# Graph-attention phase: tokens transposed by DMA transfers instead of TensorE, normalised three steps ahead

## What was changed

The normalised tokens are split into halves before they are transposed: ScalarE copies the high half, GpSimd subtracts for the low half, and the SP queue transposes both by eight DMA transfers per step into a buffer of two steps. The TensorE transposes, their PSUM bank and the copies and subtractions out of it are gone; the bank goes to a second one for the weighted sums. Normalisation runs three steps ahead instead of two, with a third input buffer, and the loop begins at step -2. On GpSimd `ln` moves ahead of `add_bv`.

```diff
@@ -133 +133 @@ buffers
-        xin = a.sb("x_in", [P, 2, TILES, D], F32)
+        xin = a.sb("x_in", [P, 3, TILES, D], F32)
...
-        zh = a.sb("zT_high", [P, KC, TOK], F16)
-        zl = a.sb("zT_low", [P, KC, TOK], F16)
+        znh = a.sb("z_high", [P, TILES, D], F16)
+        znl = a.sb("z_low", [P, TILES, D], F16)
+        zh = a.sb("zT_high", [P, 2, KC, TOK], F16)
+        zl = a.sb("zT_low", [P, 2, KC, TOK], F16)
...
-        zT_ps = a.ps("zT_ps", [P, TOK])
...
-        o_ps = a.ps("pv_ps", [P, 512])
+        o_ps = [a.ps(f"pv_ps{n}", [P, 512]) for n in range(2)]
...
-        FIRST, LAST = -1, STEPS
+        FIRST, LAST = -2, STEPS
@@ sync
-            sp.dma_start(xin[:, 1], x_v[1]).then_inc(x_in[1], 16)
+            for n in (1, 2):
+                sp.dma_start(xin[:, n], x_v[n]).then_inc(x_in[n], 16)
+
+            def turn(s):
+                reach(sp, proj_done, NP * (s.i - 1))
+                for t in range(TILES):
+                    c = slice(P * t, P * t + P)
+                    sp.wait_ge(zl_done, TILES * s.i + t + 1)
+                    sp.dma_start_transpose(out=zh[:, s.par, :, c], in_=znh[:, t, :]).then_inc(zT_in, 16)
+                    sp.dma_start_transpose(out=zl[:, s.par, :, c], in_=znl[:, t, :]).then_inc(zT_in, 16)
 
             def body(s):
...
-                if 0 <= s.b and ahead.b < STEPS:
-                    sp.wait_ge(z_done, TILES * (s.i + 1))
-                    sp.wait_ge(xres_done, s.i + 1)
-                    sp.dma_start(xin[:, s.par], x_v[ahead.i]).then_inc(x_in[s.par], 16)
...
+                if s.b >= -1 and far.b < STEPS:
+                    sp.wait_ge(z_done, TILES * (s.i + 2))
+                    sp.wait_ge(xres_done, s.i + 2)
+                    sp.dma_start(xin[:, far.i % 3], x_v[far.i]).then_inc(x_in[far.i % 3], 16)
+                if ah.b < STEPS:
+                    turn(ah)
+
+            turn(Step(0, 0))
@@ gpsimd
+            def z_low(s, t):
+                pool.wait_ge(zh_done, TILES * s.i + t + 1)
+                if t == 0:
+                    reach(pool, zT_in, ZT * s.i)
+                g.tensor_tensor(znl[:, t, :], z[:, t, :], znh[:, t, :], ALU.subtract).then_inc(zl_done, 1)
...
-                prev, nx, ah = s.plus(-1), s.plus(1), s.plus(2)
+                prev, nx, ah = s.plus(-1), s.plus(1), s.plus(3)
...
-                if s.b < 0:
+                if s.b == -1:
                     make_mask(nx)
                     add_bv(nx)
...
+                if ah.b < STEPS:
+                    ln(ah)
                 if nx.b >= 1 and nx.b < STEPS:
                     add_bv(nx)
                 if main:
                     subtract(s, 2)
                 if ah.b < STEPS:
-                    ln(ah)
+                    z_low(ah, 0)
+                    z_low(ah, 1)
                 if main:
                     subtract(s, 3)
+                if ah.b < STEPS:
+                    z_low(ah, 2)
+                    z_low(ah, 3)
+                if main:
                     residual(s, 0)
                     residual(s, 1)
 
             pool.wait_ge(const_set, 2)
             ln(Step(0, 0))
+            for t in range(TILES):
+                z_low(Step(0, 0), t)
@@ scalar
-            def zT_high(s, k):
-                act.wait_ge(zT_done, KC * s.i + k + 1)
-                s_.copy(zh[:, k, :], zT_ps[:]).then_inc(zTh_done, 1)
+            def z_high(s, t):
+                act.wait_ge(z_done, TILES * s.i + t + 1)
+                if t == 0:
+                    reach(act, zT_in, ZT * s.i)
+                s_.copy(znh[:, t, :], z[:, t, :]).then_inc(zh_done, 1)
...
                     normalise(ah, 0)
                     normalise(ah, 1)
                     normalise(ah, 2)
+                    z_high(ah, 0)
+                    z_high(ah, 1)
                 if proj:
                     proj_high(nx, 5)
...
                     normalise(ah, 3)
+                    z_high(ah, 2)
+                    z_high(ah, 3)
@@ vector
-            def zT_low(s, k):
-                dve.wait_ge(zTh_done, KC * s.i + k + 1)
-                v.tensor_tensor(zl[:, k, :], zT_ps[:], zh[:, k, :], ALU.subtract).then_inc(zTl_done, 1)
...
-                v.reciprocal(rs[:, t % 2, :], o3[:, :, HD]).then_inc(rs_done, 1)
+                v.reciprocal(rs[:, t % 2, :], o3[t % 2][:, :, HD]).then_inc(rs_done, 1)
@@ tensor
-            def zT(s, k):
-                if k == 0:
-                    pe.wait_ge(z_done, TILES * (s.i + 1))
-                reach(pe, zTl_done, KC * s.i + k)
-                for t in range(TILES):
-                    last = nc.tensor.transpose(zT_ps[:, P * t:P * t + P], z[:, t, P * k:P * k + P], ident[:])
-                last.then_inc(zT_done, 1)
-
             def proj(s, n):
                 reach(pe, projl_done, NP * s.i + n - 1)
+                if n == 0:
+                    pe.wait_ge(zT_in, ZT * (s.i + 1))
...
-                reach(pe, o_done, TILES * s.i + t)
+                reach(pe, o_done, TILES * s.i + t - 1)
...
-                if turn:
-                    zT(nx, 0)
                 if main:
                     scores(s, 0)
                 if tail:
                     pT(prev, 3)
-                if turn:
-                    zT(nx, 1)
-                if tail:
                     pv(prev, 2)
-                if turn:
-                    zT(nx, 2)
                 if main:
                     scores(s, 1)
```

More of the change, by code:

```diff
@@ L170, in gnn_phase @@
         p_ps = a.ps("pT_ps", [P, 2 * 512])
-        o_ps = a.ps("pv_ps", [P, 512])
+        o_ps = [a.ps(f"pv_ps{n}", [P, 512]) for n in range(2)]
         s3 = s_ps[:, 512 - KC * P:512 + KC * P].rearrange("p (j c) -> p j c", j=NJ)
         p3 = p_ps[:, 0:NJ * P].rearrange("p (j c) -> p j c", j=NJ)
-        o3 = o_ps[:, 0:HEADS * VW].rearrange("p (h c) -> p h c", h=HEADS)
+        o3 = [o[:, 0:HEADS * VW].rearrange("p (h c) -> p h c", h=HEADS) for o in o_ps]
         sem = a.sem
@@ L183, in gnn_phase @@
         wh_done, wl_done = sem("wh_done"), sem("wl_done")
-        x_in = [sem("x_in0"), sem("x_in1")]
+        x_in = [sem(f"x_in{n}") for n in range(3)]
         adj_in = sem("adj_in")
@@ L188, in gnn_phase @@
         pool_chain, rstd_done, xres_done = sem("pool_chain"), sem("rstd_done"), sem("xres_done")
-        z_done, zT_done, zTh_done, zTl_done = sem("z_done"), sem("zT_done"), sem("zTh_done"), sem("zTl_done")
+        z_done, zh_done, zl_done, zT_in = sem("z_done"), sem("zh_done"), sem("zl_done"), sem("zT_in")
         proj_done, projh_done, projl_done = sem("proj_done"), sem("projh_done"), sem("projl_done")
@@ L196, in gnn_phase @@
         NP = 2 * KC + TILES
-        FIRST, LAST = -1, STEPS
+        ZT = 16 * 2 * TILES
+        FIRST, LAST = -2, STEPS
         block = ctx.enter_context(nc.Block())
@@ L215, in _ @@
                              adj_v[0]).then_inc(adj_in, 16)
-            sp.dma_start(xin[:, 1], x_v[1]).then_inc(x_in[1], 16)
-            def body(s):
-                ahead, prev = s.plus(2), s.plus(-1)
-                if 0 <= s.b and ahead.b < STEPS:
-                    sp.wait_ge(z_done, TILES * (s.i + 1))
-                    sp.wait_ge(xres_done, s.i + 1)
-                    sp.dma_start(xin[:, s.par], x_v[ahead.i]).then_inc(x_in[s.par], 16)
-                if ahead.b < STEPS:
+            for n in (1, 2):
[7 more added lines that the diff above has]
+                    sp.dma_start_transpose(out=zl[:, s.par, :, c], in_=znl[:, t, :]).then_inc(zT_in, 16)
+            def body(s):
+                ahead, prev, ah, far = s.plus(2), s.plus(-1), s.plus(3), s.plus(4)
+                if s.b >= -1 and ahead.b < STEPS:
                     reach(sp, mask_done, s.i + 2)
@@ L292, in add_bv @@
                 reach(pool, x1_done, TILES * (s.i - 1))
-                g.tensor_tensor(xres[:, s.par], xin[:, s.par], bvrow[:].unsqueeze(1).to_broadcast([P, TILES, D]),
+                g.tensor_tensor(xres[:, s.par], xin[:, s.i % 3], bvrow[:].unsqueeze(1).to_broadcast([P, TILES, D]),
                                 ALU.add).then_inc(xres_done, 1)
             def body(s):
-                prev, nx, ah = s.plus(-1), s.plus(1), s.plus(2)
+                prev, nx, ah = s.plus(-1), s.plus(1), s.plus(3)
                 main, tail = 0 <= s.b < STEPS, prev.b >= 0
-                if s.b < 0:
+                if s.b == -1:
                     make_mask(nx)
@@ L337, in normalise @@
                     act.wait_ge(rstd_done, s.i + 1)
-                    reach(act, zT_done, KC * s.i)
-                s_.activation(z[:, t, :], xin[:, s.par, t, :], ACT.Identity, bias=nmr[:, t:t + 1],
+                    reach(act, zl_done, TILES * s.i)
+                s_.activation(z[:, t, :], xin[:, s.i % 3, t, :], ACT.Identity, bias=nmr[:, t:t + 1],
                               scale=rstd[:, t:t + 1]).then_inc(z_done, 1)
-            def zT_high(s, k):
-                act.wait_ge(zT_done, KC * s.i + k + 1)
-                s_.copy(zh[:, k, :], zT_ps[:]).then_inc(zTh_done, 1)
```

(53 more changed lines are left out.)

## The program it belongs to

```python
x = x + gnn(layernorm(x), adj)      # phase 1, the only one that the diff touches
x = x + ffn(layernorm(x))           # phases 2 (attention and mix) and 3 (MLP)

def gnn(z, adj, ...):               # 128 graphs, 64 nodes, D = 384, 12 heads of 32
    q, k, v = z @ Wq + bq, z @ Wk + bk, z @ Wv + bv
    scores = q @ k.T / sqrt(32) + beta * adj
    scores = where(adj > 0, scores, -9e15)
    return softmax(scores) @ v
```

## Where the time went without the edit

| | |
|---|---|
| time, median of 3 runs | 1947.14 us (1946.41 to 1954.31) |
| profiled execution: its own time | 1950.85 us |
| profiled execution: span | 1949.1 us |
| mean granted TensorE clock | 0.967 |
| PE busy | 1800.0 us (92%) |
| DVE busy | 1218.0 us (62%) |
| ACT busy | 770.6 us (40%) |
| POOL busy | 409.5 us (21%) |

### Its profile

How to read it: one execution, slowest core, us unless ns; L and a number is a source line. 1 busy time by engine, 2 the same in 40 slices (tenths; PEclk the granted TensorE clock), 3 DMA queues, 4 the chain that set the end, 5 groups by cost and what they waited for, 6 DMA issues and landing times. The chain is left out here.

```text
span 1949.1 us, 50920 instructions
## 1 busy us (share of the span) xinstructions
PE 1800.0 (92%) x21934; PEld 1092.3 (56%) x21934; DVE 1218.0 (62%) x2547; ACT 770.6 (40%) x1258; POOL 409.5 (21%) x473
## 2 busy tenths in 40 slices
PE   5999999999946899999999958999999999999999
PEld 2666666666633566666666635555555555555554
DVE  5777777777746767666676637555555555555554
ACT  3454555545324545454545414323222222222221
POOL 3566656565431000010101000000000000000000
PEclk9999999999858999999999987999999999999999
DMA  3112121211140112121211024222222222222210
GB/s 106 57 43 76 46 73 46 73 61 42 36 140 17 34 37 64 34 66 34 66 34 50 18 90 125 65 66 68 69 67 69 67 68 77 81 67 65 65 33 33
DMA packets 142058, 118.29 MB, mean 61 GB/s; under 512 B 78883, under 2 KB 141350, under 8 KB 141862
## 3 DMA queue, kind: packets, MB, share of 16 engines
q1 hardware_dynamic: 141862, 115.40, 19.4%
HBM read 65.04 MB, written 37.75 MB: 53 GB/s over the span
## 5 line engine op out<-in xcount | busy, mean ns | idle before, releaser
L898 ACT ACTIVATE mlp_act<-mlp_u_ps,mlp_u_bias,mlp_u_scale 128x512 f32<-128x512 f32 x192 | 149.3, 777 | 500.7 <-PE mlp_u_ps L1075 500.7
L977 DVE TENSOR_SCALAR mlp_act_high<-mlp_act,mlp_act_scale 128x512 f16<-128x512 f32 x192 | 93.2, 486 | 337.4 <-ACT mlp_act L898 297.1
L1092 PE MATMUL mlp_y_ps<-mlp_w_high,mlp_act_high 128*128 128x384 f16 x768 | 250.4, 326 | 1.0 <-DVE mlp_w_low L969 1.0
L1094 PE MATMUL mlp_y_ps<-mlp_w_high,mlp_act_low 128*128 128x384 f16 x768 | 250.4, 326 | 0.0
L1093 PE MATMUL mlp_y_ps<-mlp_w_low,mlp_act_high 128*128 128x384 f16 x768 | 250.4, 326 | 0.0
L1073 PE MATMUL mlp_u_ps<-mlp_zT_high,mlp_w_high 128*128 128x512 f16 x576 | 219.4, 381 | 5.6 <-DVE mlp_w_low L1050 5.6
L1074 PE MATMUL mlp_u_ps<-mlp_zT_low,mlp_w_high 128*128 128x512 f16 x576 | 219.3, 381 | 0.0
L1075 PE MATMUL mlp_u_ps<-mlp_zT_high,mlp_w_low 128*128 128x512 f16 x576 | 219.3, 381 | 0.0
L979 DVE SCALAR_TENSOR_TENSOR mlp_act_low<-mlp_act,mlp_act_scale,mlp_act_high 128x512 f16<-128x512 f32 x192 | 144.2, 751 | 6.9
L851 POOL TENSOR_SCALAR mlp_minus_mean<-mlp_mean_var 128x4 f32<-128x4 f32 x16 | 3.7, 234 | 640.6 <-DVE mlp_mean_var L942 640.6
L278 POOL TENSOR_TENSOR gnn_scores<-gnn_scores,gnn_row_max 128x768 f32<-128x768 f32 x64 | 94.3, 1474 | 167.9 <-DVE gnn_row_max L477 167.9
(11 more groups left out here) (337 smaller groups left out, 4819.2 us busy)
## 6 DMA issues: line engine op xcount, KB each, us to landing
gnn_x_in<-in_x_dram SPq DMA_DIRECT2D x16, 768.0 KB, 4.6
x_dram<-gnn_x_out SPq DMA_DIRECT2D x16, 768.0 KB, 4.7
mix_x_in<-x_dram SPq DMA_DIRECT2D x16, 768.0 KB, 6.1
h_dram<-mix_h_out SPq DMA_DIRECT2D x16, 768.0 KB, 4.3
mlp_h_in<-h_dram SPq DMA_DIRECT2D x16, 768.0 KB, 4.8
mlp_x_in<-x_dram SPq DMA_DIRECT2D x16, 768.0 KB, 6.3
out_dram<-mlp_out SPq DMA_DIRECT2D x16, 768.0 KB, 3.6
mlp_w_staging<-in_L_ffn_W_dram SPq DMA_DIRECT2D x6, 768.0 KB, 8.7
```

What stands on the lines that cost most here:

```text
L898: s_.activation(act32[:, c % 2, :], u_ps[c % BANKS][:], ACT.Gelu, bias=ubias[:, c:c + 1], scale=us[:, 0:1]).then_inc(gelu_done, 1)
L1092: mm(y, ah[:, c % RING, tk], w2h[:, c, :], start=c == 0, stop=False)
L1094: last = mm(y, al[:, c % RING, tk], w2h[:, c, :], start=False, stop=c == FC - 1)
```

## On the chip

Run time went down by 0.81%.

| | before | after |
|---|---|---|
| time, median | 1947.76 us (6 runs, 1946.41 to 1954.31) | 1932.63 us (6 runs, 1929.99 to 1938.73) |
| ratio, 95% interval | | 0.9919 (0.9900 to 0.9938) |
| profiled execution: time, span | 1950.85, 1949.1 us | 1929.99, 1928.2 us |
| mean step in the loop | 31.52 us | 29.55 us |
| first scores begin | 44.4 us | 61.3 us |

The mean step is taken from the first projection evacuated in a step, over 12 steps: (462.78 - 84.51) / 12 and (451.12 - 96.47) / 12.

A forecast was written before the change was run, and what follows sets the result against it. TensorE was taken to set the pace of the first phase. From 1947 us, 42 came off for the loop, 11 were added for the start and 3 for GpSimd waits: 1919 us, range 1903 to 1938 us.

The forecast's parts named there:

- The start: Before the first scores: step 1 normalised before ScalarE may evacuate the first projection, then waits for step 2's factors, costing 11 us.
- The loop: TensorE's first phase: removed transposes and waits for VectorE save 2.8 us a step, 42 us over 15 steps.
- The transfers: Transposing DMA transfers in the loop: they run a step ahead and should be hidden; no cost was counted.
- GpSimd's fuller order: GpSimd in the loop: four added subtractions, about 4 us a step, to some 80% busy; small waits cost 3 us.
- the strongest rival: GpSimd's order falls behind, TensorE waits 3 us a step, 45 us in all, ending near 1960 us; 0.06 for slower.
- The second bank: Weighted sums in the loop: their waits for their bank, 3.9 us per 14 steps, would go.

## Review

### Why the direction was right and two terms were off

**What made the kernel faster.** TensorE sets the pace of the first phase, and two things left it: twelve float32 transposes a step, 1.9 us of its busy time, and 0.9 us a step of waits for VectorE, which had to empty the one bank of the transposes and the one bank of the weighted sums. The step fell from 31.52 to 29.55 us, by 1.97 us, and the stretch from the first scores to the last by 35.1 us. The start gave 16.9 us of it back, and the kernel ended 15.1 us lower by the medians (20.9 us in the two profiled executions), where 28 us were forecast.

What each of the two was worth was tested. A kernel with all of the change, but one bank for the weighted sums and twelve transposes of a constant in each step, for which nobody waits, has a step of 30.65 us. With the same number of transposes on TensorE as before it is 0.87 us shorter, as much as the waits that vanished (8.4 and 3.9 us in 14 steps). The same kernel without those transposes has 29.69 us, so their 1.85 us of busy time was worth 0.96 us a step. The other way round, transposes gone and waits kept, was not run. The kernel with the constant transposes took 1948.00 us, the time of before (ratio 0.9995). That the two times are equal is a coincidence: its loop is 17.8 us shorter than before, and its first scores begin 15.9 us later.

**The loop, forecast 42 us, measured 35.1.** The forecast was 2.8 us a step, 1.9 of transposes and 0.9 of waits, in 15 steps. The waits came in full. The failed step of the argument is that each microsecond of transposes would be one of time; about half of it was. At 1.97 us a step, 15 steps give 29.6 us. The other 5.5 us lie at both ends of the stretch and were not forecast: in the kernel before TensorE's clock was at its lower level of 1.2 GHz for 17.5 us between the first and the last scores, in the kernel after for 1.1 us. That this is the reason for them is an estimate from these lengths, not a test.

In the loop TensorE now stops by itself, within groups of score matmuls, for up to 1.25 us every second step or so; these groups are 9.7 us longer than usual over 380 us, against 2.3 us before. Putting TensorE work back makes the stops shrink: twelve constant transposes a step brought them from 10.4 to 4.6 us, and the whole kernel paid 15 us for 27.7 us of added work. Leaving out the transposing transfers left seven of the stops in place (6.8 us), so they are not mainly contention with the DMA engines. They are waits for instructions: in all eight traces each of 58 stops lies at the same place of every 256 instructions of TensorE, and ends 1.2 to 1.7 us after a packet of 16 KiB on the queue called "instruction" has landed. Such a place passes every 5.4 us on average in the kernel after. At the stop at 239.47 us the 256 instructions before it had passed in 2.5 us, and the load of the next ones, from 238.30 to 239.64 us, came too late. Transposes, longer per instruction, give it time, as the constant ones showed. Between those two kernels the stops differ by 5.8 us in 380 us, 0.45 us a step, which is half of the 0.89 us that the transposes were not worth; where the other half went stays open. The Trainium skill (Runtime: NRT & Kernel Launch, Instruction fetch mechanics) says that the sequencer loads its instructions in blocks of 16 KiB by DMA while it runs, and that a block's boundary is mostly hidden. This trace agrees on the blocks: the queue "instruction" moved 2.54 MB in 155 packets. Most boundaries are hidden here too, but between 100 and 480 us TensorE stopped within score matmuls at 9 of some 70, once for 1.25 us.

**The start, forecast 11 us, measured 16.9.** The first cause was seen: ScalarE normalises step 1 before it may evacuate the first projection, and so the first evacuation came at 37.68 us, where 33.5 us were forecast and 26.41 us stood before. With two steps of lead, where that order is gone, the first scores came 11.3 us earlier, which is the forecast term. Part of this agreement is luck, since the term was to consist of waits alone. TensorE stood still for 5.7 and 3.7 us there, against 0.7 and 1.4 us with two steps of lead, which is 7.4 us. After each of the two pauses its clock was at the lower level, so that 9 matmuls started 0.43 us apart instead of 0.22 us, and 18 others 0.32 us instead of 0.16 us; from this I estimate 4.8 us for the clock. What was missed besides is a second order, in the setup: GpSimd subtracts the four low halves of step 0 before its all-reduce over the weights. They end at 16.66 us, and the all-reduce starts 5.7 us after them, at 22.36 us instead of 16.51 us. Scales, weight halves, statistics and projections all hang on it. With those four subtractions alone moved to VectorE it started at 18.04 us, the first scores came 4.6 us earlier and the kernel took 1928.41 us. The two parts, 11.3 and 4.6 us, make 15.9 of the 16.9 us.

**The transfers, forecast hidden.** TensorE never waits for them in the loop, but only because of the third step of lead. With two steps the kernel took 1989.25 us: eight transfers issued one behind the other let TensorE wait 2.7 us a step. The step grew by 1.8 us more; the lower clock after each wait is the likely reason (0.90 to 0.96 granted on average, against 1.00), which no run tests alone. Hidden or not, they may not be quite free: left out from step 2 on, the kernel took 1926.33 us, 6.3 us less by the medians and 3.5 us by the ratios, which is within their intervals. The Trainium skill (VectorE: DVE Perf Modes, The three transpose paths) has the DMA's way as the slow one for 128 by 128 elements, 1309 ns against 390 ns on TensorE. This trace agrees in kind: twelve transposes kept TensorE busy for 1.9 us a step, while the transfers occupied the SP queue for 10 us and more.

**GpSimd's fuller order, forecast 3 us, and as the strongest rival 45 us.** Its subtractions took 917 ns each where 998 was assumed, and its busy share rose to 78%, as forecast (80%). ScalarE now waits 78.6 us for its row subtractions between 60 and 520 us, where it waited 5.9 us, but TensorE shows one wait of 1.1 us for ScalarE's exponentials in the whole loop. The rival did not occur.

**The second bank, forecast to give 0.3 us a step.** It gives nothing: with one bank and all the rest of the change the kernel took 1932.45 us against 1932.63. The wait that it was to remove was gone without it (0.3 us in the whole loop, 3.9 us before).

### What to carry to other kernels

When work leaves a full engine, its busy time is the most that can come back: here 1.85 us of transposes a step were worth 0.96 us, because between the short matmuls that were left the next instructions came too late. The waits that left with them did come back in full. Before deepening a pipeline, follow the setup in each engine's own order: a step moved ahead of the loop on one engine (four subtractions of 0.9 us) pushed an all-reduce behind it by 5.9 us and everything that hung on it. Count a pause of TensorE at more than its length: the matmuls behind it ran at half the clock. And ask how long a transfer path takes from end to end before choosing the lead: eight transfers in a row never held TensorE with three steps of lead, and with two the kernel was 57 us slower.

### What the runs showed of the hardware

- TensorE takes its instructions in blocks of 256, and can be stopped by them: between two matmuls of one group, with no wait in the program, two starts lay 0.4 to 1.7 us apart, where four matmuls start every 0.03 us. All 58 such stops in eight traces lie at the same place of every 256 instructions, 1.2 to 1.7 us after the landing of a 16 KiB packet on the instruction queue.
- GpSimd's all-reduce over partitions is busy for 0.40 us, but started 4.7 to 6.2 us after its last input or its turn in every trace (5.7 us in the kernel after, 6.2 us after its last input with the subtractions moved away).
- A DMA transpose of 128 by 384 float16 held the SP queue for 1.25 us, and at times for 2.7 us; the queue issues them one behind the other.
- After TensorE had stood still for 5.7 us, its matmuls of 128x512 took 0.63 us instead of 0.38 us; the granted clock was 0.51 from 35.8 us, within the pause, to 42.7 us.
